# Two layers of a graph network on one core: direct gather tiles counted by phase, and a last node chunk that covers one tile

## The chip, the cores and the metric

The kernel runs on one core of a Trainium2 chip. The metric is the device time of one launch in microseconds (us), median of several runs. A core has five engines with a queue of instructions each: TensorE (PE in the profile, its weight loads PEld), VectorE (DVE), ScalarE (ACT), GpSimd (POOL) and SyncE (SP). SP, ACT and POOL also issue DMAs; the profile names their issuing queues SPq, ACTq and POOLq. Engines wait for each other on semaphores.

## The reference

6250 nodes with 96 features, 106250 edges sorted by destination (each node's self loop among them), 32 features per edge. In short:

```python
h = relu(layernorm(x))
# layer 0, over edges: messages and gates, summed by destination
e   = concat(h[src], edge_attr)
msg = gelu(e @ mW1 + mb1) @ mW2 + mb2
g   = sigmoid(gelu(e @ gW1 + gb1) @ gW2 + gb2)
agg = segment_sum(msg * g, dst)
x   = x + layernorm(h + gelu(concat(h, agg) @ uW1 + ub1) @ uW2 + ub2)
h = relu(layernorm(x))
# layer 1, over edges: a mean and a maximum by destination
mean = segment_sum(h[src], dst) / degree
out1 = batch_norm(h @ W_self1 + mean @ W_neigh1)
hp   = relu(h @ W_pool + b_pool)
out2 = batch_norm(h @ W_self2 + segment_max(hp[src], dst) @ W_neigh2)
x = x + leaky_relu(out1 + out2)
```

## The kernel before

**Tiles, groups, chunks.** Edges are cut into 832 tiles of 128, four tiles to a group, so 208 groups (`NG`). Nodes are cut into 13 chunks (`NCH`) of 512, each four tiles of 128. The thirteenth chunk holds 106 of the 6250 nodes, all in its first tile, and before the change every chunk stage handles all four of its tiles (or its 512 columns).

**Stages**, in order of time: `prepare` (chunks: layernorm, product with the first weights, rows of 192 floats stored to `table0` in DRAM); edge phase 0 (`edges0`, groups: the source rows are gathered from `table0`); `update` (chunks: the rest of layer 0, layernorm, rows of 193 floats stored to `table1`); `self_part` (chunks: one product); edge phase 1 (`edges1`, groups: rows gathered from `table1`, summed and scanned for the maximum); `outs` (chunks: layer 1's products and the statistics of batch norm); `finish` (chunks: normalization and the store of the result).

**How rows are gathered.** A group's four tiles come by one indirect DMA each, issued by POOL (`gather0`, `gather1`; L642 and L691): POOL spends about a microsecond on each. In some groups the fourth tile comes another way, as a *direct tile*: 64 of its rows by single DMAs issued on SP's queue and 64 on ACT's (`fetch_direct`, L401). For that a queue first loads up to 24 row addresses into registers (L397) and then issues one DMA for each row. `DIRECT` lists the groups with a direct tile: 33 of 208, spread evenly, in both edge phases alike. The rows of the n-th direct tile are spread over the steps from `DIRECT[n-1]-2` to `DIRECT[n]-3`, so a tile with six steps has 10 or 11 rows per step on each queue, one with seven has 9 or 10.

**What orders the work.** Each engine's queue is a hand-written loop; a step of it serves one group (or chunk), and within a step of SP the order is: indices for POOL every fourth group (L450), addresses for a later direct tile once per tile (L458), in phase 1 a mask for two groups at every even group (`load_masks`, L533), and then the step's direct rows. A mask is a broadcast load into `stream`, two halves in turn. DVE's scan over a group (L1320) waits for that group's mask, and the transposes of its result on PE (L1050), the evacuation on ACT (L835) and the picks on PE (L1030) stand behind it. POOL may gather group `at` once PE has summed group `at-4` (a ring of four groups of rows, the wait on `rows_added` or `rows_summed`). PE's sums of phase 1 are L1062, the transposes of gathered rows L1042.

**The start.** SP loads the nodes of the direct tiles (`direct_nodes`, L430) behind the first two pieces of x; POOL turns them into byte offsets for both tables (L614) ahead of its part in `prepare` (L624, L629).

## Time and profile before

| | |
|---|---|
| Median of 3 runs | 2248.56 us (2240.7 to 2249.3) |
| The profiled execution's own time | 2247.22 us |
| Its span, first to last instruction | 2245.4 us |
| PE busy, DVE busy, POOL busy | 73%, 72%, 72% of the span |
| ACT busy | 25% |
| TensorE clock granted, mean | 0.926 |
| Indirect gathers on POOL, each phase | 797 |
| Single-row DMAs on SP's queue, both phases | 2 x 2122 |
| Single-row DMAs on ACT's queue, both phases | 2 x 2112 |

Busy shares are averages over stages that differ in what limits them, and instructions that issue DMAs or load registers are not counted as busy: SP has no busy time at all in this page, and ACT's 25% leaves out its 4224 DMA issues. POOL's indirect gathers are counted.

### The profile page before, as it was taken

The numbers are of one execution on the slowest core, as the hardware profiler recorded it, in microseconds if no ns is written. First come the engines' busy times: TensorE is split into PE (matmuls) and PEld (weight loads), VectorE is DVE, ScalarE is ACT, GpSimd is POOL, SyncE is SP. The second block draws the span as 40 slices with busy tenths as digits, with TensorE's granted clock in tenths as the row PEclk, the third lists the DMA queues.
The fourth block names the chain that finished last, engine by engine and source line by source line (L and its number), as shares of the span: only waits on it lengthen the run. The fifth ranks groups of instructions, "written<-read, shape, count | busy, mean of one in ns | idle before, by whom it ended". The sixth has DMA issues, their size and how long they took to land.

```text
span 2245.4 us, 53497 instructions
## 1 busy us (share of the span) xinstructions
PE 1642.3 (73%) x9097; PEld 1210.7 (54%) x9097; DVE 1619.0 (72%) x7012; ACT 571.2 (25%) x1744; POOL 1608.5 (72%) x1725
## 2 busy tenths in 40 slices
PE   6787787777777877778776667666776667676775
PEld 4454454444454554545555656655665656565652
DVE  6666666666666766667757877777887778777787
ACT  5222222222222222222642222222222222222212
POOL 4777777777777777774757777777777777777744
PEclk8999999999999999999879998999889988989886
DMA  6333333333333333332134555554554445454531
GB/s 211 97 97 95 97 98 97 98 98 98 98 97 99 98 98 92 98 98 71 52 100 119 126 124 122 126 126 120 123 125 124 119 122 124 120 125 123 120 97 65
DMA packets 151525, 243.41 MB, mean 108 GB/s; under 512 B 57608, under 2 KB 106769, under 8 KB 151185
## 3 DMA queue, kind: packets, MB, share of 16 engines
q0 software_dynamic: 76512, 157.21, 28.7%
q1 hardware_dynamic: 65788, 79.37, 12.0%
q10 hardware_dynamic: 8885, 3.42, 0.8%
q14 instruction: 264, 2.16, 0.3%
q8 instruction: 76, 1.25, 0.2%
HBM read 226.49 MB, written 13.26 MB: 107 GB/s over the span
## 4 chain that ended last, share of the span: by engine, by line
ACTq 24%; DMA 17%; issue 16%; DVE 16%; PE 9%; SPq 9%; ACT 7%; POOL 2%; DVEq 1%; POOLq 0%
ACTq L401 17%; DMA rows<-table,indices 13%; ACTq L397 6%; SPq L401 6%; DVE edge_work L1195 4%; DVE sum_feat L1223 3%; DMA stream<-same_dst 3%; ACT edge_work L774 2%; POOL rows L691 2%; PE ps L1030 2%; SPq L397 2%; ACT tanh L765 2%; PE ps L1042 1%; ACT ends L835 1%; DVE onehot L1214 1%
## 5 line engine op out<-in xcount | busy, mean ns | idle before, releaser
L691 POOL DMA_INDIRECT rows<-table,indices x797 | 755.8, 948 | 271.6 <-issue 258.0
L642 POOL DMA_INDIRECT rows<-table,indices x797 | 755.9, 948 | 253.3 <-issue 253.0
L835 ACT ACTIVATE ends<-ps,is_end 128x96 f32<-128x96 f32 x832 | 215.7, 342 | 790.9 <-PE ps L1050 359.6
L1320 DVE TENSOR_TENSOR_SCAN scanned<-stream,ps 96x512 f32<-96x512 f32 x208 | 252.4, 1214 | 196.6 <-issue 104.2
L931 PE MATMUL ps<-onehot,edge_work 128*97 128x128 f32 x1664 | 230.4, 283 | 204.3 <-DVE sum_feat L1223 192.5
L1214 DVE TENSOR_SCALAR onehot<-ps,dst_rel,gate 128x128 f32<-128x128 f32 x832 | 337.6, 406 | 45.1 <-DVE gate L1204 41.2
L931 PEld LDWEIGHTS ps<-onehot,edge_work 128*97 128x97 f32 x1664 | 194.4, 167 | 316.7 <-issue 278.6
L1030 PE MATMUL ps<-onehot,ends 128*96 128x128 f32 x1664 | 256.0, 303 | 120.5 <-ACT ends L835 89.2
L920 PE MATMUL ps<-w_edge,stream 128*128 128x384 f32 x832 | 311.3, 497 | 6.1 <-ACT edge_work L777 5.0
L1299 DVE TENSOR_SCALAR onehot<-ps,dst_rel 128x128 f32<-128x128 f32 x832 | 282.0, 339 | 33.3 <-PE ps L1062 31.3
L1062 PE MATMUL ps<-onehot,rows 128*97 128x128 f32 x1596 | 242.5, 299 | 78.9 <-DVE onehot L1299 78.2
L1030 PEld LDWEIGHTS ps<-onehot,ends 128*96 128x96 f32 x1664 | 215.9, 181 | 150.9 <-ACT ends L835 112.1
L1195 DVE CUSTOM_DVE_ANT_0 edge_work<-edge_work,ps 128x96 f32<-128x96 f32 x832 | 161.5, 249 | 145.4 <-ACT edge_work L774 141.6
L1062 PEld LDWEIGHTS ps<-onehot,rows 128*97 128x97 f32 x1596 | 205.8, 182 | 97.4 <-DVE onehot L1299 96.5
L774 ACT ACTIVATE edge_work<-ps 128x384 f32<-128x384 f32 x208 | 102.2, 491 | 574.4 <-issue 498.5
L1223 DVE TENSOR_TENSOR sum_feat<-sum_feat,ps 97x128 f32 x832 | 231.5, 278 | 2.8 <-PE ps L931 1.0
L1313 DVE TENSOR_TENSOR max_feat<-max_feat,ps 96x128 f32 x832 | 230.9, 278 | 1.3 <-DVE max_feat L1313 0.3
L1307 DVE TENSOR_TENSOR sum_feat<-sum_feat,ps 97x128 f32 x832 | 228.6, 275 | 0.4 <-issue 0.2
L920 PEld LDWEIGHTS ps<-w_edge,stream 128*128 128x128 f32 x832 | 157.5, 196 | 125.9 <-issue 45.3
L1042 PE MATMUL ps<-ident,rows 128*96 128x128 f32 x798 | 141.8, 304 | 103.2 <-DMA rows<-table,indices 99.6
L938 PE MATMUL ps<-rows,ident 128*128 128x384 f32 x416 | 178.5, 512 | 0.2 <-DMA rows<-table,indices 0.2
L1042 PEld LDWEIGHTS ps<-ident,rows 128*96 128x96 f32 x798 | 95.3, 139 | 127.8 <-DMA rows<-table,indices 121.7
(127 smaller groups left out, 1593.2 us busy)
## 6 DMA issues: line engine op xcount, KB each, us to landing
stream<-same_dst SPq DMA_DIRECT2D x104, 384.0 KB
direct_rows<-table SPq DMA_DIRECT2D x2122, 0.8 KB
direct_rows<-table SPq DMA_DIRECT2D x2122, 0.8 KB
direct_rows<-table ACTq DMA_DIRECT2D x2112, 0.8 KB
direct_rows<-table ACTq DMA_DIRECT2D x2112, 0.8 KB
rows<-table,indices POOLq DMA_INDIRECT x1594
stream<-in_edge_attr_t SPq DMA_DIRECT2D x52, 256.0 KB
table<-rows SPq DMA_DIRECT2D x13, 386.0 KB, 3.4
```

The costliest lines, as they stand in the source:

```text
L401: engine.dma_start(direct_bytes[to:to + 1, n % 2, 0:width], table_bytes[phase][0:1, bass.ds(nodes[kind][i % PER_LOAD], width)])\
L642: nc.gpsimd.indirect_dma_start(rows[:, slot, j * ROW0:(j + 1) * ROW0], None, table0[:, :], bass.IndirectOffsetOnAxis(ap=indices[:, at % (4 ...
L691: nc.gpsimd.indirect_dma_start(rows[:, slot, j * ROW1:(j + 1) * ROW1], None, table1[:, :], bass.IndirectOffsetOnAxis(ap=indices[:, at % (4 ...
L920: last = nc.tensor.matmul(ps[:, 2 * (slot % 2) + j, 0:2 * ROW0], stream[:, at // QUAD % 4, at % QUAD * P:(at % QUAD + 1) * P], w_edge[:, 2 ...
L931: last = nc.tensor.matmul(ps[0:D + 1, 4 + slot % 2, j * P:(j + 1) * P], msg[:, slot % 2, j, :], onehot[:, slot % 2, j, :], start=True, sto ...
L1030: last = nc.tensor.matmul(ps[0:D, 6 + slot % 2, j * P:(j + 1) * P], ends[:, slot % 2, j, :], onehot[:, slot, j, :], start=True, stop=True)
L1042: last = nc.tensor.transpose(ps[0:D, slot % 2, j * P:(j + 1) * P], tile1(at, j)[:, D + 1:ROW1], ident[:, :])
L1062: last = nc.tensor.matmul(ps[0:D + 1, 4 + slot % 2, j * P:(j + 1) * P], tile1(at, j)[:, 0:D + 1], onehot[:, slot, j, :], start=True, stop= ...
L1214: last = nc.vector.tensor_scalar(onehot[:, slot % 2, j, :], columns_ps, dst_rel[:, bass.ds(at * GROUP + j, 1)], gate[:, slot % 2, j:j + 1] ...
L1223: nc.vector.tensor_tensor(window, window, ps[0:D + 1, 4 + slot % 2, j * P:(j + 1) * P], ALU.add)\
L1299: last = nc.vector.tensor_scalar(onehot[:, slot, j, :], columns_ps, dst_rel[:, bass.ds(at * GROUP + j, 1)], None, ALU.is_equal)
L1320: nc.vector.tensor_tensor_scan(scanned[:, slot % 2, :], stream[0:D, slot, :], ps[0:D, slot % 2, :], 0.0, ALU.mult, ALU.max).then_inc(scan_ ...
```

## The change

It has two parts. First, the number of direct tiles becomes a number per phase: 33 in phase 0 as before, 31 in phase 1. The list of phase 1 is spread anew, so its direct tiles stand at other groups: of the steps between them 16 are seven groups long and 15 six, where before 4 were seven and 29 six. `direct_nodes` and `direct_offsets` hold phase 0's rows from partition 0 and phase 1's from partition 64; they are loaded by two DMAs in place of one, POOL waits for both, and waits once more for its two multiplications. Second, `tiles(at)` is 1 for the thirteenth chunk and 4 for all others, and every chunk stage uses it: loops over tiles run once, and operations over 512 columns (or 384) cover 128 (or 96). In `edges1` the three tiles of `self_part`'s first product that hold no node are left out.

```diff
+TILES = -(-N // P)
-N_DIRECT = 33
-DIRECT = [LEAD + (NG - 4 - LEAD) * (n + 1) // N_DIRECT for n in range(N_DIRECT)]
+N_DIRECT = (33, 31)
+DIRECT = [[LEAD + (NG - 4 - LEAD) * (n + 1) // count for n in range(count)] for count in N_DIRECT]
+SECOND = 64
...
+def tiles(at):
+    return TILES - 4 * at if isinstance(at, int) and at == NCH - 1 else 4
+
+def columns_of(at):
+    return bass.ds(at * CHUNK, P * tiles(at))
+
-def tiles_gathered(at):
-    return GROUP - (2 if at == NG - 1 else 1 if at in DIRECT else 0)
+def tiles_gathered(at, phase):
+    return GROUP - (2 if at == NG - 1 else 1 if at in DIRECT[phase] else 0)
...
-            sp.dma_start(direct_nodes[:, :], src_direct).then_inc(nodes_loaded, 16)
+            for phase in range(2):
+                count = N_DIRECT[phase]
+                sp.dma_start(direct_nodes[SECOND * phase:SECOND * phase + count, :],
+                             src_direct[N_DIRECT[0] * phase:N_DIRECT[0] * phase + count, :]).then_inc(nodes_loaded, 16)
...
-            pool.wait_ge(nodes_loaded, 16)
+            pool.wait_ge(nodes_loaded, 32)
             for phase, width in enumerate((ROW0, ROW1)):
-                nc.gpsimd.tensor_scalar(direct_offsets[:, phase, :], direct_nodes[:, :], 4 * width, None, ALU.mult)\
+                used = slice(SECOND * phase, SECOND * phase + N_DIRECT[phase])
+                nc.gpsimd.tensor_scalar(direct_offsets[used, :], direct_nodes[used, :], 4 * width, None, ALU.mult)\
                   .then_inc(offsets_made, 1)
+            pool.wait_ge(offsets_made, 2)
...
-                for j in range(tiles_gathered(at)):
+                for j in range(tiles_gathered(at, 1)):
                     nc.gpsimd.indirect_dma_start(
                         rows[:, slot, j * ROW1:(j + 1) * ROW1], None, table1[:, :],
...
-                    sp.dma_start(tile_rows(table1)[:, bass.ds(at * 4, 4), :],
-                                 out_rows[:, slot, :].rearrange("p (t f) -> p t f", f=ROW1))\
+                    sp.dma_start(tile_rows(table1)[:, bass.ds(at * 4, tiles(at)), :],
+                                 out_rows[:, slot, 0:tiles(at) * ROW1].rearrange("p (t f) -> p t f", f=ROW1))\
...
-                    for j in range(4):
+                    for j in range(tiles(at)):
                         last = nc.tensor.matmul(ps[:, 6 + slot % 2, j * D:(j + 1) * D],
                                                 h_feat[:, bass.ds(at * CHUNK + j * P, P)],
                                                 w_pool[:, :], start=True, stop=True)
...
-                    chunk = x_nodes[:, bass.ds(at * 4, 4), :]
-                    nc.gpsimd.tensor_tensor(chunk, chunk, y_tile[:, slot, :, :], ALU.add).then_inc(finish_added, 1)
+                    chunk = x_nodes[:, bass.ds(at * 4, tiles(at)), :]
+                    nc.gpsimd.tensor_tensor(chunk, chunk, y_tile[:, slot, 0:tiles(at), :], ALU.add)\
+                      .then_inc(finish_added, 1)
```

All other chunk operations change in the way of the last four pieces.

SP's queue in phase 1, from the mask for groups 74 and 75 (`stream<-same_dst`) to that for 78 and 79. Before, the rows of a direct tile (`direct_rows<-table1`, xN is N DMAs) and the register loads (`TENSOR_LOAD`) between the masks are:

```order
L533 DMA stream<-same_dst 96x1024
L401 DMA direct_rows<-table1 1x772 x14
L397 TENSOR_LOAD direct_src
L401 DMA direct_rows<-table1 1x772 x8
L450 DMA indices<-in_src_lanes 128x16
L533 DMA stream<-same_dst 96x1024
L401 DMA direct_rows<-table1 1x772 x10
L458 DMA direct_src<-direct_offsets 1x16x8
L401 DMA direct_rows<-table1 1x772 x6
L397 TENSOR_LOAD direct_src
L401 DMA direct_rows<-table1 1x772 x5
L533 DMA stream<-same_dst 96x1024
```

The same stretch of SP's queue after the change:

```order
L550 DMA stream<-same_dst 96x1024
L415 DMA direct_rows<-table1 1x772 x9
L475 DMA direct_src<-direct_offsets 1x16x8
L415 DMA direct_rows<-table1 1x772 x9
L467 DMA indices<-in_src_lanes 128x16
L550 DMA stream<-same_dst 96x1024
L415 DMA direct_rows<-table1 1x772 x3
L411 TENSOR_LOAD direct_src
L415 DMA direct_rows<-table1 1x772 x16
L550 DMA stream<-same_dst 96x1024
```

Between two masks stood 22 and 21 rows with a register load each; now 18 and 19, with one register load in the two stretches together.

PE's queue at the end of `update`, where the rows of chunks eleven and twelve (counted from zero, so twelve is the last) are transposed (`ps<-ident,rows`) and multiplied with the pool weights, up to `self_part`. Before:

```order
L981 MATMUL ps<-ident,rows 96x128 x4
L997 MATMUL ps<-w_pool,h_feat 128x96 x4
L981 MATMUL ps<-ident,rows 96x128 x4
L997 MATMUL ps<-w_pool,h_feat 128x96 x4
L1011 MATMUL ps<-h_feat,w_self 96x512 x6
```

After the change:

```order
L1007 MATMUL ps<-ident,rows 96x128 x4
L1023 MATMUL ps<-w_pool,h_feat 128x96 x4
L1007 MATMUL ps<-ident,rows 96x128
L1023 MATMUL ps<-w_pool,h_feat 128x96
L1037 MATMUL ps<-h_feat,w_self 96x512 x6
```

The last chunk's four transposes and four products have become one each. On POOL the indirect gathers of phase 1 go from 797 to 799; those of phase 0 stay at 797, at the same groups.

## Rows read from the trace of the kernel before

**Rows 1.** Busy time by stretch: the two edge phases.
```profile
core 0: us, PE busy (x) PEld busy (x) DVE busy (x) ACT busy (x) POOL busy (x), PEclk, DMA share, GB/s
45.00:1054.00 1009.00, 791.89 (x3390) 498.36 (x3390) 682.48 (x3797) 244.55 (x625) 755.94 (x797) 0.97 0.37 96
1147.00:2171.00 1024.00, 706.14 (x5109) 620.93 (x5107) 793.58 (x2695) 229.44 (x893) 755.58 (x797) 0.91 0.50 121
```

**Rows 2.** POOL's waits: line, releaser, us in total, times, longest.
```profile
POOL rows L691 <- issue: 258.0, 795, 2.4
POOL rows L642 <- issue: 253.0, 796, 10.1
```

**Rows 3.** POOL in order of time, phase 1: start, us, [idle before].
```profile
1168.22 0.95 POOL L691 DMA_INDIRECT rows<-table,indices  x1 [0.30 <-issue]
...
1329.96 0.95 POOL L691 DMA_INDIRECT rows<-table,indices  x1 [0.30 <-issue]
...
1782.33 0.95 POOL L691 DMA_INDIRECT rows<-table,indices  x1 [2.01 <-issue]
```

**Rows 4.** Waits of SP's queue from 1500 to 1900 us, all of them.
```profile
SPq L533 <- DVE scanned L1320: 1.2, 4, 0.4
SPq L458 <- PE ps L1062: 0.4, 1, 0.4
```

**Rows 5.** SP's queue in order of time, three masks of phase 1.
```profile
1706.36 0.57 SPq L533 DMA_DIRECT2D stream<-same_dst  x1
...
1767.83 0.57 SPq L533 DMA_DIRECT2D stream<-same_dst  x1
...
1868.32 0.32 SPq L533 DMA_DIRECT2D stream<-same_dst  x1
```

**Rows 6.** SP's queue, masks around a direct tile with seven steps.
```profile
1630.27 0.32 SPq L533 DMA_DIRECT2D stream<-same_dst  x1
...
1656.01 0.42 SPq L533 DMA_DIRECT2D stream<-same_dst  x1
```

**Rows 7.** DVE in order of time, one scan of phase 1.
```profile
1776.82 1.22 DVE L1320 TENSOR_TENSOR_SCAN scanned<-stream,ps 96x512 f32<-96x512 f32 x1 [2.82 <-issue]
```

**Rows 8.** POOL in order of time: the first gather of each phase.
```profile
45.02 1.23 POOL L642 DMA_INDIRECT rows<-table,indices  x1 [10.08 <-issue]
...
1146.76 1.11 POOL L691 DMA_INDIRECT rows<-table,indices  x1 [13.36 <-DMA table<-rows]
```

**Rows 9.** Chain of waits at the end of prepare: start, us, what.
```profile
37.88 2.60 PE ps L888 x16
```

**Rows 10.** Chain of waits at the end of update.
```profile
1127.48 1.18 ACT y_tile L789 x3
...
1138.13 0.87 PE ps L981 x4
1139.02 0.70 DVE h_feat L1253
...
1139.76 2.04 PE ps L997 x8
1141.82 0.50 ACT rows L810
```

**Rows 11.** Groups by line and shape: busy us, mean ns of one, idle before.
```profile
L1313 DVE TENSOR_TENSOR max_feat<-max_feat,ps 96x128 f32 x832 | 230.9, 278 | 1.3 <-DVE max_feat L1313 0.3
...
L1334 DVE TENSOR_TENSOR sum_feat<-ps,h_feat 96x512 f32<-96x512 f32 x13 | 8.8, 678 | 4.5 <-PE ps L1083 4.5
...
L721 POOL TENSOR_TENSOR x_nodes<-x_nodes,y_tile 128x384 f32<-128x384 f32 x7 | 7.0, 998 | 5.7 <-DVE y_tile L1374 5.5
```

**Rows 12.** Chain of waits at the start of the kernel.
```profile
1.66 4.40 DMA direct_nodes<-in_src_direct
```

**Rows 13.** PE in order of time: the same eight matmuls at either clock.
```profile
1710.99 1.11 PE L1030 MATMUL ps<-onehot,ends 128*96 128x128 f32 x8 [1.22 <-ACT h_feat L839]
...
1726.81 2.02 PE L1030 MATMUL ps<-onehot,ends 128*96 128x128 f32 x8 [3.43 <-ACT ends L835]
```

More of the change, by code:

```diff
@@ L84, in walk_edges, with landed, direct_in_work @@
         body(Step(s // RING, s % RING, RING, NG))
-def tiles_gathered(at):
-    return GROUP - (2 if at == NG - 1 else 1 if at in DIRECT else 0)
-def landed(at):
-    return 16 * sum(tiles_gathered(g) for g in range(at % RING, at + 1, RING))
-def direct_in_work(at):
-    n = next((n for n, group in enumerate(DIRECT) if at < group - LEAD), None)
+def tiles(at):
[4 more added lines that the diff above has]
+    return GROUP - (2 if at == NG - 1 else 1 if at in DIRECT[phase] else 0)
+def landed(at, phase):
+    return 16 * sum(tiles_gathered(g, phase) for g in range(at % RING, at + 1, RING))
+def direct_in_work(at, phase):
+    n = next((n for n, group in enumerate(DIRECT[phase]) if at < group - LEAD), None)
     if n is None:
         return None
-    first = DIRECT[n - 1] - LEAD if n else 0
-    return n, at - first, DIRECT[n] - LEAD - first
+    first = DIRECT[phase][n - 1] - LEAD if n else 0
+    return n, at - first, DIRECT[phase][n] - LEAD - first
 def share(rows, step, steps):
@@ L378, in fetch_direct @@
             at = step.item()[0]
-            work = direct_in_work(at)
+            work = direct_in_work(at, phase)
             if work is None:
@@ L393, in fetch_direct @@
                         if n >= 2:
-                            wait(engine, (rows_added, rows_summed)[phase], DIRECT[n - 2] + 1)
+                            wait(engine, (rows_added, rows_summed)[phase], DIRECT[phase][n - 2] + 1)
                         hold(engine, sp_passed if engine is nc.sync else act_passed)
@@ L640, in gather0 @@
                 hold(pool, pool_passed)
-                for j in range(tiles_gathered(at)):
+                for j in range(tiles_gathered(at, 0)):
                     nc.gpsimd.indirect_dma_start(
@@ L689, in gather1 @@
                 hold(pool, pool_passed)
-                for j in range(tiles_gathered(at)):
+                for j in range(tiles_gathered(at, 1)):
                     nc.gpsimd.indirect_dma_start(
@@ L787, in update @@
                     wait(act, update_x_added, at - 1)
-                    for j in range(4):
+                    for j in range(tiles(at)):
                         last = nc.scalar.activation(y_tile[:, slot % 2, j, :], h_tile[:, slot % 2, j, :], ACT.Identity,
@@ L800, in update @@
                     wait(act, update_stored[slot], turn * 16)
-                    for j in range(4):
+                    for j in range(tiles(at)):
                         last = nc.scalar.activation(out_rows[:, slot, j * ROW1:j * ROW1 + D],
@@ L818, in self_part @@
                 wait(act, self_product, at + 1)
[L819 removed]
+                nc.scalar.activation(self_feat[0:D, columns_of(at)], ps[0:D, slot, 0:P * tiles(at)], ACT.Copy)\
                   .then_inc(self_kept, 1)
@@ L877, in prepare @@
                     wait(pe, prep_copied, at - 1)
-                    for j in range(4):
+                    for j in range(tiles(at)):
                         last = nc.tensor.transpose(ps[0:D, slot, j * P:(j + 1) * P],
@@ L886, in prepare @@
                     wait(pe, prep_evac, at - 1)
-                    for j in range(4):
+                    for j in range(tiles(at)):
                         last = nc.tensor.matmul(ps[:, 2 + 2 * slot + j // 2, (j % 2) * ROW0:(j % 2 + 1) * ROW0],
@@ L979, in update @@
                     wait(pe, update_copied, at - 1)
-                    for j in range(4):
+                    for j in range(tiles(at)):
                         last = nc.tensor.transpose(ps[0:D, 4 + slot % 2, j * P:(j + 1) * P],
@@ L987, in update @@
                     wait(pe, update_residual, at - 1)
-                    for j in range(4):
+                    for j in range(tiles(at)):
                         last = nc.tensor.matmul(ps[:, 2 + slot % 2, j * D:(j + 1) * D], u_chunk[:, slot % 2, j * P:(j + 1) * P],
@@ L995, in update @@
                     wait(pe, update_evac, at - 1)
-                    for j in range(4):
+                    for j in range(tiles(at)):
                         last = nc.tensor.matmul(ps[:, 6 + slot % 2, j * D:(j + 1) * D],
@@ L1092, in finish @@
                     wait(pe, finish_leaky, at - 1)
-                    for j in range(4):
+                    for j in range(tiles(at)):
                         last = nc.tensor.transpose(ps[:, 6 + slot, j * D:(j + 1) * D],
@@ L1102, in _, with moments @@
             nc.vector.memset(w_edge[:, :, :], 0.0).then_inc(edge_weights_zero, 1)
-            def moments(of, to, slot, done, ready):
+            def moments(at, of, to, slot, done, ready):
                 hold(dve, dve_passed)
-                for j in range(4):
+                for j in range(tiles(at)):
                     nc.vector.bn_stats(stats[:, slot, j, :], of(j)).then_inc(done[0], 1)
@@ L1110, in moments @@
                 hold(dve, dve_passed)
-                for j in range(4):
+                for j in range(tiles(at)):
                     last = nc.vector.bn_aggr(to[:, slot, j, :], stats[:, slot, j, :])
```

141 lines of the change are left out of this document (73 added, 68 removed).

## The prediction, made before the changed kernel had run

> **What bounds the kernel now.** I read the busy times by stretch first [rows 1]. The two edge phases take 1009 and 1024 of the span's 2245.4 us, so the kernel is these two. POOL runs 797 gathers in each and is busy 756 us in both, yet the second is 15 us longer. POOL's waits say why [rows 2]: 253.0 us of idle time at the gathers of phase 0, of which 10.1 is one wait for `prepare`, so 242.9 over 795 gathers, 0.3055 each. That is the plain gap between two gathers, as POOL in order of time shows it: [0.30] before each, and from 1168.22 to 1329.96, 129 gathers on, 1.254 us per gather [rows 3]. Phase 0 therefore runs at POOL's own pace from end to end. In phase 1 the same wait sums to 258.0 over 795 gathers: 258.0 − 242.9 = **15.1 us of real stalls**, such as the [2.01] before the gather at 1782.33 [rows 3].
>
> What releases them is named "issue", so I followed it back. POOL waits for PE's sums four groups earlier; PE stood behind its transposes of a scanned group; and DVE's scan at 1776.82 had idled 2.82 us [rows 7] for the mask that SP issued at 1767.83 [rows 5], 9.0 us before. A late mask is either issued late or slow to land. SP's queue from 1500 to 1900 us waits for 1.2 + 0.4 us in all [rows 4]: it works without a pause. From 1706.36 to 1868.32 it issues 16 masks' worth, 10.1 us for each pair of groups, in a stretch whose direct tiles have six steps [rows 5]; around a tile with seven steps three pairs take 25.7 us, 8.6 each [rows 6]. POOL, at 1.254 us per gather, needs for six groups with one direct tile 23 gathers, 28.8 us or 9.6 a pair, and for seven groups 27, 33.9 us or 9.7 a pair. So SP's issue is slower than POOL wherever direct tiles are six apart (29 of 33) and faster where they are seven apart. Over the phase: SP 29 × 3 × 10.1 + 4 × 3.5 × 8.6 = 999 us against 775 × 1.254 = 972 for POOL. SP falls 27 us behind; the lead of the ring of groups takes up part of it and 15.1 show as stalls.
>
> **Direct tiles in phase 1.** Phase 0 keeps its 33 tiles at the same groups, with POOL as its bound: no change. In phase 1, 15 tiles have six steps and 16 seven. SP's work becomes 15 × 3 × 10.1 + 16 × 3.5 × 8.6 = 936 us, POOL's 777 × 1.254 = 974: SP is now 38 us ahead and has to wait. A six-step tile still loses 3 × (10.1 − 9.6) = 1.5 us, but a seven-step one regains 3.5 × (9.7 − 8.6) = 3.9, and the two alternate, so the loss never adds up to a stall. What is late next is POOL itself, as in phase 0. I take all 15.1 us as won. The price is two more gathers, 2 × 1.254 = 2.5. Net **−12.6**; the bounds are +2.5 (every stall stays) and −12.6 (none does). I take the far end because SP's row is nearest to it: a queue with 1.6 us of waiting in 400 [rows 4] is the limit by itself.
>
> The Trainium skill, page "DMA: Bandwidth & Descriptors", section "Issuing engines are not separate DMA queues", speaks against this: what an issuing engine spends on a DMA is by that page usually small beside the transfer itself. By that rule, taking issue work off SP would give nothing and this term would be +2.5. The trace disagrees in the two rows named: SP's queue hardly waits [rows 4], and the DMA engines are busy for a share of 0.50 [rows 1].
>
> **Start.** The chain of waits begins with the load of `direct_nodes`, 4.40 us from 1.66 on [rows 12]. A second load is issued behind it on SP, which takes 0.32 to 0.57 us by the masks [rows 5], and POOL has one wait more, at most a gap such as 0.30 [rows 3]: **+0.8**. The bounds are 0 (POOL waits 10.08 us for the table at 45.02 anyway [rows 8]) and +4.4, a whole load behind the first. The loads queued behind it on SP move by the same half microsecond, and these have `prepare` to land in. The Trainium skill, same page, section "Why a DMA increments its semaphore by 16 and not by 1", has a DMA run on the largest number of engines up to 16 that divides its slowest dimension: 11 for 33 rows and one for 31. By that rule the second load would be the slower one and the start nearer its upper bound, an estimate from that page; no row here shows it.
>
> **The last chunk: prepare.** Its end is on the path, since POOL's first gather waits for the table [rows 8]. The chain there has 2.60 us of PE L888 x16, eight records for each of chunks eleven and twelve [rows 9]. Six of the 16 go: 6 × 0.163 = 1.0. The evacuation behind them shrinks as a 512-column one does in [rows 10, 11], 0.70 to about 0.28, and the last ACT piece by half of 0.50: **−1.7**, between −1.0 (PE alone) and −2.4 (if four transposes such as the 0.87 in [rows 10] count too).
>
> **The last chunk: update.** POOL's first gather of phase 1 waits 13.36 us for the last store of `table1` [rows 8], so the chain at the end of `update` is the path too. On it the last chunk has [rows 10]: ACT's three further pieces of `y_tile`, 1.18 us, which go except for some 0.1; the transposes L981, 0.87 to a quarter, −0.65; the copy L1253, 0.70 to the 0.28 of a 128-column operation [rows 11], −0.42; the products L997, 2.04 to a quarter, −1.53; and ACT's L810, half of 0.50, −0.25. That is −3.9; for a store of a quarter of the bytes I add an estimated −0.5: **−4.4**. It is −2.8 if ACT's pieces and the store turn out to be covered, −5.0 if the stages ahead of them gain as well. `self_part`'s last chunk also shrinks, and so do the three pieces left out of `edges1`; these I cost at nothing. POOL fills its ring of four groups while PE does `self_part`, so PE's first sums are not what POOL waits for. Without that cover it would be a gain of at most 1.3 us.
>
> **The last chunk: outs and finish.** In `outs` two DVE operations of 678 ns become ones of 278 [rows 11]: **−0.8**. In `finish` POOL's last addition goes from 998 ns to about a quarter [rows 11]: **−0.7**. Either is 0 if another chunk ends last.
>
> **Sum.** 0.8 − 1.7 − 4.4 − 12.6 − 0.8 − 0.7 = −19.4. It is made against the profiled execution's own time, 2247.22, giving 2227.8; the median of the runs shown lies 1.3 above that, and on its scale the time is 2248.56 − 19.4 = **2229 us**.
>
> **Rivals.**
> *The stalls stay* (chance 0.18). The mask is late because it, or the rows of the direct tiles, take long to land and not because SP issues them late. For it: 9.0 us lie between the mask's issue and its scan [rows 5, 7], and the DMA share of phase 1 is the higher one [rows 1]. Against it: SP's saturated queue [rows 4]. The sum loses 15.1: −4.3, **2244**; with half of the stalls left, 2237.
> *The node edits do nothing* (0.12). The stages end by something that the last chunk's width does not touch, the landing of the last store above all, and POOL's first gathers stay where they are. For it: gathers wait for "DMA table" [rows 8], and only PE's, DVE's and ACT's pieces are known to shrink. Against it: those pieces stand in the chain one behind the other [rows 10]. Phase 1 and the start are left, −12.6 + 0.8 = −11.8: **2237**.
> *PE becomes the bound* (0.04), slower than before. TensorE's granted clock falls to 1.2 GHz after idle time: eight matmuls take 2.02 us after 3.43 us idle, 1.11 otherwise [rows 13], 1.8 times as long. PE's 706 us over 208 groups are 3.4 us a group at a mean of 0.91 [rows 1], about 3.2 at the full clock and 5.8 at half; POOL needs 799 × 1.254 / 208 = 4.8. So a group at half clock costs 1.0 us. Phase 1's 0.91 means half clock in about 18% of 1024 us, some 38 groups. Once POOL and SP no longer lag, PE idles at other places; with 19 more such groups the whole gain of 19.4 is gone, from there on the kernel is slower, and with 38 more, twice today's, it takes 2229 + 38 = **2267**. Against it: the long idle times come from late masks, which get rarer.
>
> **How the numbers follow.** The main case has the remaining 0.66. Its own range is 2221 to 2236. At best the start costs 0 and prepare and update stand at their upper ends: −21.5, 2227, less the half dozen microseconds by which the fastest run before lies under the median (2240.7). At worst the start costs 4.4 and update gives 2.8: −14.2, 2234, and 2 us of stalls are left. The range given, **2220 to 2240**, adds the second rival and that half of the first that keeps only part of the stalls; outside lie about 0.15 above and 0.05 below. A measurement of this kernel can tell about 0.5%, 11 us, from no change, so below 2237.3 counts as faster: the main case and most of the cases near 2237, **0.78**; no change **0.18**; slower only by PE's clock, **0.04**.
>
> **What would show it.** POOL's waits at the gathers of phase 1 should sum to 0.3055 × 797 = 244 us, and SP's queue should wait for DVE's scans for tens of microseconds in that phase: if it still waits for next to nothing and POOL's sum stays near 258, the SP step is wrong. If SP waits and POOL's sum is still high, landing was the cause. POOL's first gathers should start at 45.0 + 0.8 − 1.7 = 44.1 and at 1146.8 − 0.9 − 4.4 = 1141.5; the load of the second part of `direct_nodes` should land half a microsecond behind the first. The granted clock of phase 1 should be 0.91 or above. Wrong is the prediction as a whole if phase 1 still takes over 1020 us, or phase 0 other than 1009.

## The result, and the profile after

Four runs of the changed kernel have a median of 2221.09 us (2216.68 to 2228.46), four of the kernel before 2244.97 us (2240.7 to 2249.3). The ratio is **0.9882** (95% interval 0.9861 to 0.9904), a gain of 26 us by the ratio and 24 by the medians, where 19.4 were forecast. Later rounds give 0.9888 (0.9875 to 0.9902). Faster was right and the gain was undersized: the ratio times the four runs' median before is 2218.5 us, just under the range that began at 2220, and the median itself lies just inside it.

The profiled execution of the changed kernel took 2228.46 us, the slowest of its four, with a span of 2226.6 us. Its phases, to be read against [rows 1]:

```profile
core 0: us, PE busy (x) PEld busy (x) DVE busy (x) ACT busy (x) POOL busy (x), PEclk, DMA share, GB/s
45.00:1054.00 1009.00, 795.09 (x3397) 500.04 (x3398) 683.94 (x3800) 244.58 (x625) 754.21 (x797) 0.97 0.37 97
1142.00:2152.00 1010.00, 703.65 (x5097) 612.27 (x5098) 806.15 (x2690) 229.57 (x891) 755.91 (x799) 0.92 0.49 124
```

Phase 1 has two gathers more and takes 14 us less. POOL's waits (line, releaser, us in total, times, longest), to be read against [rows 2]:

```profile
POOL rows L661 <- issue: 251.6, 796, 8.9
POOL rows L710 <- issue: 243.0, 796, 0.3
```

The longest wait between two gathers of phase 1 is now 0.3 us where it was 2.4: no stall is left. SP's queue over the whole of phase 1, of which [rows 4] showed a piece, waited before:

```profile
SPq L533 <- DVE scanned L1320: 11.9, 14, 5.2
SPq L458 <- PE ps L1062: 10.8, 7, 3.7
```

And in the changed kernel, on the same two lines:

```profile
SPq L475 <- PE ps L1088: 62.0, 26, 5.5
SPq L550 <- DVE scanned L1346: 25.3, 20, 10.9
```

So far it went as forecast. POOL's first gathers, against [rows 8], did not:

```profile
45.09 1.23 POOL L661 DMA_INDIRECT rows<-table,indices  x1 [8.93 <-issue]
...
1146.58 1.11 POOL L710 DMA_INDIRECT rows<-table,indices  x1 [10.90 <-DMA table<-rows]
```

Both stand where they stood (45.02 and 1146.76), and 44.1 and 1141.5 were forecast. The pieces at the end of `update` did shrink, against [rows 10] (start, us, what):

```profile
1141.18 0.23 PE ps L1007
...
1141.43 0.30 DVE h_feat L1279
...
1141.77 0.76 PE ps L1023 x2
...
1142.55 0.26 ACT rows L834
```

What they gave was lost ahead of them, and the granted clock differs there. From 1085 to 1105 us it was 0.92 in the profile before and 0.69 in this one (the kernel before first; columns as above):

```profile
1085.00:1105.00 20.00, 18.11 (x97) 12.23 (x96) 15.10 (x78) 13.78 (x36) 13.27 (x19) 0.92 0.26 81
```
```profile
1085.00:1105.00 20.00, 19.29 (x77) 12.66 (x77) 12.65 (x69) 11.59 (x31) 11.01 (x15) 0.69 0.19 61
```

PE ran at half clock, 1.2 of 2.4 GHz, for some 9 us longer there. Whether that belongs to the change needs more profiles.

A table of the span by POOL's gathers, for pairs of executions (us; "between" is from the end of phase 0's last gather to phase 1's first, "tail" from the end of the last gather to the end):

```
                 first    phase 0   between  phase 1  stalls  tail    span     gather
                 gather   gathers            gathers  in it                    period
before            45.02    999.12   102.61   1014.09  15.1    84.57   2245.4   1.254
before, again     44.94    999.07   102.46   1016.45  17.3    83.60   2246.5   1.254
changed           45.09    997.21   104.28    999.51   0.1    80.55   2226.6   1.251
changed, again    44.63    996.60    98.43    999.03   0.1    78.54   2217.2   1.251
```

Phase 0 has no edit and is 2.2 us shorter in both changed profiles, as each gather took 1.251 us in place of 1.254. Over both phases that is about 4.5 of the 24.0 us by which the two changed profiles are shorter on average; whether it belongs to the change is asked below.

### The profile page after: what moved, and what is told of

Its sections match the earlier page's. It is cut to its first block, busy times and chain, and to the rows that moved or that the text cites. A ratio compares the mean times of both kernels' runs of the same rounds, so it can differ in the third digit from the quotient of the medians.

```text
span 2226.6 us, 52872 instructions
## 1 busy us (share of the span) xinstructions
PE 1639.1 (74%) x9064; PEld 1202.6 (54%) x9064; DVE 1622.8 (73%) x6994; ACT 565.7 (25%) x1732; POOL 1604.9 (72%) x1727
## 3 DMA queue, kind: packets, MB, share of 16 engines
q1 hardware_dynamic: 64732, 78.40, 11.8%
## 4 chain that ended last, share of the span: by engine, by line
DMA 26%; ACTq 22%; DVE 15%; issue 13%; PE 12%; ACT 6%; POOL 4%; DVEq 1%; POOLq 0%
DMA rows<-table,indices 25%; ACTq L415 16%; ACTq L411 6%; DVE edge_work L1221 4%; DVE sum_feat L1249 4%; POOL rows L710 3%; PE ps L1068 3%; ACT edge_work L798 2%; ACT tanh L789 2%; PE ps L1088 2%; DVE onehot L1240 1%; PE ps L1056 1%; PE ps L1076 1%; PE ps L957 1%; ACT ends L860 1%
## 5 line engine op out<-in xcount | busy, mean ns | idle before, releaser
L710 POOL DMA_INDIRECT rows<-table,indices x799 | 755.9, 946 | 254.5 <-issue 243.0
L1056 PE MATMUL ps<-onehot,ends 128*96 128x128 f32 x1664 | 245.9, 294 | 86.5 <-ACT ends L860 60.3
L1056 PEld LDWEIGHTS ps<-onehot,ends 128*96 128x96 f32 x1664 | 206.9, 176 | 121.0 <-ACT ends L860 84.3
L1088 PEld LDWEIGHTS ps<-onehot,rows 128*97 128x97 f32 x1600 | 213.8, 187 | 21.5 <-DVE onehot L1325 20.5
L1068 PEld LDWEIGHTS ps<-ident,rows 128*96 128x96 f32 x800 | 86.8, 135 | 245.5 <-DMA rows<-table,indices 237.0
```

The lines of the kernel that those rows point to most:

```text
L710: nc.gpsimd.indirect_dma_start(rows[:, slot, j * ROW1:(j + 1) * ROW1], None, table1[:, :], bass.IndirectOffsetOnAxis(ap=indices[:, at % (4 ...
L1056: last = nc.tensor.matmul(ps[0:D, 6 + slot % 2, j * P:(j + 1) * P], ends[:, slot % 2, j, :], onehot[:, slot, j, :], start=True, stop=True)
L1068: last = nc.tensor.transpose(ps[0:D, slot % 2, j * P:(j + 1) * P], tile1(at, j)[:, D + 1:ROW1], ident[:, :])
L1088: last = nc.tensor.matmul(ps[0:D + 1, 4 + slot % 2, j * P:(j + 1) * P], tile1(at, j)[:, 0:D + 1], onehot[:, slot, j, :], start=True, stop= ...
```

## The experiments

Eighteen runs were made, three of them repeats of a kernel. The ratios are to the kernel before, with 95% intervals; "..." in an edit stands for lines left out, which carry the same change to the places that use it. The first four split the change and repeat both kernels.

**The phases alone.** All chunk stages cover four tiles.

```diff
-TILES = -(-N // P)
+TILES = NT
```

> 31 direct tiles in phase 1 and two loads of their nodes, but all chunk stages cover four tiles. Theory 1 (SP's issue time makes the stalls; the node edits are worth what the prediction says, and the profile of the changed kernel hides update's part by a longer stretch at half clock): stalls 15.1 go, two gathers cost 2.5, the start costs 0.8 to 1.8, and the drain behind the last gather gains 2.2 as in the profile: -13 to -14 us, ratio 0.994. Theory 2 (the node edits move nothing before phase 1, and the whole change of 24 us comes from phase 1): -22 us, ratio 0.990. POOL's idle time at the gathers of phase 1 is about 244 us by both.

Measured: 0.9933 (0.9916 to 0.9951), −15 us. Stalls 0.1 us, tail 80.66 us against 84.57 and 83.60. The first gather stands at 46.86 us, 1.9 later than before: with no shorter `prepare` to hide it, the second load shows its whole price. POOL waits 5.2 us for the nodes (4.2 before) and then for its own multiplications. The semaphore of the loads shows why: the one of 33 rows raises it eleven times as it lands, the one of 31 rows once, last of all, at 7.03 us (6.06 us with one load before). The time is theory 1's. Both theories let the stalls go, so this run does not test whether SP's issue time makes them.

**The chunks alone.**

```diff
-N_DIRECT = (33, 31)
+N_DIRECT = (33, 33)
```

> 33 direct tiles in both phases, the last chunk covers one tile, the nodes still come by two loads. Theory 1: prepare -1.7, update -4.4, outs and finish -1.5, start +0.8 to +1.8: -6 to -7 us, ratio 0.997, and POOL's stalls in phase 1 stay at about 15 us. Theory 2 (node edits move only outs and finish): 0 to -1 us, ratio 1.000, and the first gather of phase 1 stands where it stood.

Measured: 0.9964 (0.9952 to 0.9977), −8 us; the stalls are there, 17.7 us; the first gathers stand at 44.67 and 1141.73 us, the tail is 81.43. Theory 1's time again. The two parts add up to 23 us, the whole change to 25.

**Both kernels once more.**

> The changed kernel itself, for a second profile and more rounds. Theory 1: -20 to -21 us, ratio 0.991, with update about 4 us shorter than in the first profile of it wherever PE's stretch at half clock is as short as before. Theory 2: -24 to -26 us, ratio 0.989, with update as long as in the first profile.

> The kernel before itself, for a second profile. Theory 1: ratio 1.000; what differs between its two profiles is the stretch of update at half clock and the period of the gathers (1.251 or 1.254 us), some 2 to 8 us together. Theory 2: the two profiles agree within 2 us, and update and the gathers have the same lengths.

Measured: 0.9888 (0.9875 to 0.9902) and 0.9998 (0.9988 to 1.0008). In its second profile the changed kernel's `update` is 5.9 us shorter than in its first, with the granted clock at 1.00 from 1085 to 1105 us. Over the ten profiles of this study with a last chunk of four tiles (those here and of the kernels below) "between" has a mean of 103.8 us (102.5 to 105.6), over ten with one tile 100.3 (97.4 to 104.3): the edit is worth **3.6 us** on average, less than the profiles of one kernel differ by. The clock is not shown to set that difference: both profiles of the changed kernel have 52 us at half clock between the two phases' gathers, at other places. So the time of the changed kernel was theory 2's, and its shorter `update` theory 1's. The two profiles of the kernel before agreed within 2 us, as theory 2 had it, in the period of the gathers (1.251 or 1.254 us) too; whether that is chance went into later runs.

**Rows moved from SP to ACT, and back.** The kernel before, in phase 1 with 52 rows on SP and 76 on ACT, then with 68 and 60.

```diff
-SP_ROWS, ACT_ROWS, PER_LOAD, EARLY = 64, 64, 24, 3
+SP_ROWS, ACT_ROWS, PER_LOAD, EARLY = (64, 52), (64, 76), 24, 3
...
```

> The kernel before, but in phase 1 each direct tile has 52 of its rows on SP's queue and 76 on ACT's (64 and 64 before); tiles, gathers and transfers are the same. Theory 1 (SP's issue time makes the stalls): twelve rows of about 0.41 us less for SP in each tile, 4.9 us against the 1.5 us by which a six-step tile falls behind: the stalls of 15 to 17 us vanish, POOL's idle time at the gathers of phase 1 falls from 259 to 243 us, the kernel gains 15 to 18 us, ratio 0.993. Theory 2 (ACT's issue of direct rows delays its evacuations, and PE with them): twelve rows more for ACT, stalls grow by tens of us, ratio above 1.01. Theory 3 (the landing of masks or rows): as many transfers, stalls stay, ratio 1.000.

> The reverse: 68 rows on SP's queue and 60 on ACT's in phase 1. Theory 1: four rows or 1.6 us more for SP in each of 33 tiles, 54 us over the phase, nearly all of it as stalls: phase 1 takes 1060 to 1070 us, the kernel about 2300. Theory 2: stalls shrink from 16 to under 10 us, the kernel about 2240. Theory 3: no change, 2248.

Measured: 1.0458 (1.0433 to 1.0484) with 52 and 76, and one run of 2249.65 us with 68 and 60. Only theory 2 foresaw the first, only theory 3 the second, and none both. With 52 rows SP waits 320 us over phase 1, no scan waits for a mask any more, and yet phase 1 has 124 us of stalls, as PE now waits for ACT (1160 to 2140 us, of a phase that lasts to 2268):

```profile
PE ps L1030 <- ACT ends L835: 201.3, 92, 4.6
PE ps L1030 <- ACT h_feat L839: 72.8, 34, 4.3
```

So ACT had too little room for twelve rows and a fourth register load. With 68 rows on SP phase 1 took 1019 us instead of the 1060 to 1070 that SP's own issue time asked for: 2254 row issues took SP 526 us in all, as 2122 had in the kernel before (525). So a part of SP's time before was not its own work. That spoke against theory 1, but both runs change two queues at once.

**Twelve rows fewer on one queue alone.** The kernel before with 52 and 64 rows, and with 64 and 52. In both, DVE clears one column of `direct_rows` at the start.

```diff
-SP_ROWS, ACT_ROWS, PER_LOAD, EARLY = 64, 64, 24, 3
+SP_ROWS, ACT_ROWS, PER_LOAD, EARLY = (64, 64), (64, 52), 24, 3
...
```

> The kernel before, but in phase 1 SP issues only 52 of its 64 rows of each direct tile; ACT keeps 64. Twelve rows of each direct tile are left out and keep older values. Theory 1 (SP's issue makes masks late and the late masks make the stalls): DVE's idle time ahead of scans that ends with SP's issue falls from over 100 us to under 10, POOL's stalls from 15 to 17 us to under 2, and the drain behind the last gather by 2 to 3: -17 to -20 us, ratio 0.992. Theory 2 (ACT's issue delays the evacuations): ACT has as much to issue as before, stalls stay above 12 us, ratio 0.999. Theory 3 (what counts is both queues' rows together): stalls vanish here and with twelve rows fewer on ACT alike.

> The kernel before, but in phase 1 ACT issues only 52 of its 64 rows of each direct tile; SP keeps 64. Twelve rows of each direct tile are left out and keep older values. Theory 1: SP's queue is as full as before, masks are as late, DVE still idles about 100 us ahead of scans, stalls stay above 12 us, ratio 0.999. Theory 2: the evacuations are on time, stalls vanish, ratio 0.992. Theory 3: stalls vanish as with twelve rows fewer on SP.

Measured: 0.9905 (0.989 to 0.992) and 0.9906 (0.9891 to 0.9921). The stalls are 0.1 us in both. DVE's idle time ahead of the scans for which the profile names no releaser ("issue"), in the kernel before, with fewer rows on SP, and with fewer on ACT (1147 to 2140 us):

```profile
DVE scanned L1320 <- issue: 104.2, 52, 3.5
```
```profile
DVE scanned L1321 <- issue: 1.6, 2, 0.9
```
```profile
DVE scanned L1321 <- issue: 0.5, 1, 0.5
```

That these waits are for the masks shows in the masks' semaphores. A mask raises its semaphore 16 times as it lands, and for 68 of the 104 masks of the kernel before all 16 are recorded singly: 46 of their scans start 0.1 us or less after the last of them, and none of 63 in the changed kernel (median 5.3 us). So late masks are the cause next to the stalls, as theory 1 says. But rows taken from **ACT** bring the masks of **SP** on time, with SP's 64 rows untouched. Theories 1 and 2 fall as they stand, theory 3 is left: something that both queues use is short.

It shows in the trace as a delay between a row's issue and the start of its packet. Matching the n-th row issued on ACT's queue with the n-th row packet of that queue, and each mask with its 96 packets, gives for phase 1 (medians; us):

```
                        DMAs on      us per DMA  row: issue   mask: issue to  POOL's
                        SP and ACT   (phase/DMAs) to packet   last packet     stalls
before                  4416         0.2294      5.77         7.38            15.1
before, again           4416         0.2300      5.84         7.48            17.3
chunks alone            4416         0.2295      5.76         7.42            17.7
SP 68, ACT 60           4416         0.2306      2.55         4.10            20.5
changed                 4158         0.2402      1.70         3.40             0.1
phases alone            4158         0.2400      1.77         3.48             0.1
12 fewer on SP          4020         0.2477      1.67         3.39             0.1
12 fewer on ACT         4020         0.2477      1.15         3.08             0.1
phase 0, before         4378         0.2280      1.06         -                0.0
```

With 33 tiles in phase 1 and 64 rows on each queue, the median row starts nearly 6 us after its issue (5.8 on SP's queue as well), and a mask, issued on SP's queue, is complete 4 us later than in the changed kernel. SP's queue hardly waited [rows 4], and its issues took longer one by one: 31% of its row issues took over 0.24 us in the kernel before, 11% in the changed one. The same 2122 row issues took 525 us in the kernel before and 494 with twelve rows fewer on ACT.

The delay alone doesn't make the stalls. With 68 rows on SP and 60 on ACT it is 2.55 us, 11% of SP's row issues take over 0.24 us, and the stalls are 20.5: there SP, with 132 rows more and 12 us of waiting, issues its masks too late by its own work: 54 of 62 scans start 0.1 us or less after their mask has landed, though a mask lands sooner after its issue. So SP's own work is close to POOL's pace, and in the kernel before two things come on top: its issues are held up, and its masks land late. Why the line is short in that run, with as many DMAs, is open.

Where the line stands, the masks' semaphores tell as well. Medians in us from a mask's issue, over the 62 to 68 masks of each run for which all 16 updates are recorded singly:

```
                     15 of the 16    the 16th
before                   4.14          8.54
before, again            3.89          8.47
SP 68, ACT 60            3.93          5.36
changed                  3.84          4.41
12 fewer on ACT          3.72          4.00
```

One update of 16 is late, the other 15 are not; and of a mask's 96 packets six, one sixteenth, start 5.8 us after the issue or later, the other 90 within 3.3 (medians). A row's DMA raises its semaphore twice, once at its issue and once when it has landed. For the mask issued at 1767.83 us [rows 5] the six late packets start 6.6 to 7.8 us after the issue, one behind the other, and rows of both queues start right before them (6.6) and right after (8.2). From this I take it that every row, of either queue, passes through one and the same of the core's 16 DMA engines, and that the line stands there: an inference, as the profile names no engine of a packet.

**Fewer register loads.** The changed kernel with one load of the nodes, 33 tiles in phase 1, and registers loaded 32 at a time.

```diff
-SP_ROWS, ACT_ROWS, PER_LOAD, EARLY = 64, 64, 24, 3
+SP_ROWS, ACT_ROWS, PER_LOAD, EARLY = 64, 64, 32, 3
...
```

> The changed kernel with one load of the nodes (112 rows), 33 direct tiles in phase 1 again, and registers loaded for 32 rows at a time in place of 24, so two register loads per tile and queue in place of three. Theory 1: a register load of 24 leaves a gap of 2.1 us in SP's queue and one of 16 leaves 1.7, so two of 32 take about 5.0 in place of 5.9: 0.9 of the 1.5 us by which a six-step tile falls behind. Stalls fall below 3 us with 33 tiles, two gathers fewer than the changed kernel, and the start about 1 us earlier: 2 to 4 us below the changed kernel, ratio 0.987 to 0.989. Theory 2: stalls as with 33 tiles before, 15 us, ratio 0.994.

Measured: 0.9993 (0.998 to 1.0007), stalls 20.4 us, row delay 6.36 us. The stalls stayed, as theory 2 says, though the time is 12 us above what it gave. The gaps of the register loads took 23 us less of SP's time; its row issues took about 11 of them back (a mean of 0.354 us from one row to the next, against 0.349), and SP waited 7 us more. With the longest delay of the study the masks are late by their landing.

**What do the queues share?** Rows of 64 bytes; masks to half the partitions; rows described as four pieces. All three are the kernel before otherwise, with as many DMAs (in the first, DVE clears the column as above).

```diff
-                engine.dma_start(direct_bytes[to:to + 1, n % 2, 0:width],
-                                 table_bytes[phase][0:1, bass.ds(nodes[kind][i % PER_LOAD], width)])\
+                part_width = (width, 64)[phase]
+                engine.dma_start(direct_bytes[to:to + 1, n % 2, 0:part_width],
+                                 table_bytes[phase][0:1, bass.ds(nodes[kind][i % PER_LOAD], part_width)])\
```

> The kernel before, but each single-row DMA of phase 1 brings 64 of its 772 bytes; as many DMAs on both queues. The rest of each row is left out. Theory I (both queues share a stage that takes a time per DMA, whatever its bytes): the delay from a row's issue to its packet stays at 5.8 us, masks are complete 7.4 us after issue, stalls stay above 12 us, ratio 0.999. Theory E (the transfer itself is slow: the packets of rows, masks and gathers share engines that are full): the delay falls to 1 to 2 us, masks complete after 3.1 to 3.6 us, stalls below 2 us, ratio 0.991.

Measured: 0.9956 (0.9937 to 0.9974), row delay 6.18 us, mask 7.51 us, stalls 5.3 us. 16% of SP's row issues take over 0.24 us.

```diff
-                sp.dma_start(stream[0:D, 2 * half:2 * half + 2, :].rearrange("p a b -> p (a b)"),
-                             same_dst[2 * pair * CHUNK:2 * (pair + 1) * CHUNK].partition_broadcast(D))\
+                sp.dma_start(stream[0:D // 2, 2 * half:2 * half + 2, :].rearrange("p a b -> p (a b)"),
+                             same_dst[2 * pair * CHUNK:2 * (pair + 1) * CHUNK].partition_broadcast(D // 2))\
```

> The kernel before, but each mask is loaded to 48 of its 96 partitions; the other 48 keep older values. The count of DMAs is the same, the bytes of masks half. Theory I: row delay 5.8 us, stalls above 12 us, ratio 0.999. Theory E: half of the masks' packets go, delay 1 to 2 us, stalls below 2 us, ratio 0.991.

Measured: 0.9986 (0.9977 to 0.9995), row delay 6.22 us, mask 7.06 us, stalls 13.5 us.

The delay does not fall with the bytes of rows or masks, as theory I says. Two thirds of the stalls go with short rows, which it did not expect; with them the issues of SP are held up less, though the delay stays. The place is theory E's all the same: in both runs one of a mask's 16 updates is late (8.8 and 8.9 us, the other 15 by 4.1 and 3.5), and with half the packets three of 48 are. That a time per DMA makes the line there is argued, not shown.

```diff
+                pieces = (1, 4)[phase]
-                engine.dma_start(direct_bytes[to:to + 1, n % 2, 0:width],
+                engine.dma_start(direct_bytes[to:to + 1, n % 2, 0:width].rearrange("a (k w) -> a k w", k=pieces),
...
```

> The kernel before, but each single-row DMA of phase 1 is described as four pieces of 193 bytes in place of one of 772; rows, bytes and DMAs are the same. Theory I: delay and stalls as before, 5.8 us and 15 to 17 us, ratio 1.000 or somewhat more if four pieces cost the stage more than one. Theory E, where a row's packet always falls to one and the same engine: four pieces spread over four, delay 1 to 2 us, stalls below 2 us, ratio 0.992. The Trainium skill, page DMA: Bandwidth & Descriptors, section Why a DMA increments its semaphore by 16 and not by 1, has a transfer of one piece run on the lowest-numbered engine alone, which is what theory E would need.

> The changed kernel with one load of the nodes, 33 direct tiles in phase 1, and rows in four pieces there: the version that theory E points to. Theory E: two gathers fewer than the changed kernel at no stall, 2.5 us below it, and 1 us at the start: 2218 to 2221, ratio 0.988. Theory I: the stalls of 33 tiles are back, ratio 0.997 to 1.000.

Measured: 1.0005 (0.9994 to 1.0016) and 0.9967 (0.9955 to 0.9979), stalls 18.2 and 16.6 us. The packets in the trace still have 772 bytes, so the edit did nothing, and these two runs tell nothing of what four pieces would do. Rows spread over several engines stay the untested remedy.

**How many tiles it bears.** One load of the nodes, with 32 tiles in phase 1, and then with 35 in phase 0 as well.

```diff
-N_DIRECT = (33, 31)
+N_DIRECT = (33, 32)
...
```

> The changed kernel with one load of the nodes (96 rows) and 32 direct tiles in phase 1. Theory I (the two queues share a stage that takes about 0.228 us per DMA in phase 1): 66 rows per queue and tile count no more than that in all 4287 DMAs x 0.228 = 978 us against 998 of POOL's pace: no backlog, row delay below 3 us, POOL's stalls below 2 us, one gather fewer, so 2 us below the changed kernel with the start counted: ratio 0.988. Where the stage is slower than that, a delay near 5.8 us and stalls of several us, ratio 0.991.

> The same with 35 direct tiles in phase 0 in place of 33. Theory I: phase 0 issues 4378 + 256 = 4634 DMAs in 994 us, 0.2146 us for each, below the 0.2277 at which phase 0 ran with 33 tiles without a backlog and below the 0.228 of phase 1's full stage: row delay in phase 0 rises from 1.06 us to over 5, and phase 0 takes 4634 x 0.228 = 1057 us less what is waited for now, so at least 20 us more than 997; ratio 0.997 or above. If phase 0's stage is faster (its loads are smaller than masks), no delay, two gathers fewer, ratio 0.987.

Measured: 0.9875 (0.9854 to 0.9896), median 2220.52 us, for 32 in phase 1: no stall, row delay 3.25 us, half way and above the 3 us that theory I allowed. It is the lowest ratio of the study, though not apart from the changed kernel's by their intervals. With 35 in phase 0: 1.0084 (1.0067 to 1.01), phase 0 takes 1040 us with 45 us of stalls. That it would cost 20 us or more was right and the reason wrong: the row delay in phase 0 stays at 1.04 us with 4636 DMAs. DVE's wait for ACT's `edge_work` grows from 134 to 174 us, which points to ACT's own issue time; no run changes that alone.

**The period of the gathers.** The changed kernel with `direct_offsets` as wide as before; the changed kernel with one load of 96 rows, twice.

```diff
-        direct_offsets = sb("direct_offsets", [P, P], I32)
+        direct_offsets = sb("direct_offsets", [P, 2 * P], I32)
...
```

> The changed kernel, but direct_offsets takes 1024 bytes of each partition again as before the change (512 after it), so that the tiles allocated behind it stand at their old places. Theory 1 (the period of the gathers, 1.254 us in two profiles of the kernel before and 1.251 in four profiles with the new code, comes from where the tiles lie in SBUF): 1.254 us, the kernel 4.8 us slower than the changed one, ratio to the kernel before about 0.991. Theory 2 (it comes from the program text of POOL or SP): 1.251 us, ratio 0.989.

```diff
-            for phase in range(2):
-                count = N_DIRECT[phase]
-                sp.dma_start(direct_nodes[SECOND * phase:SECOND * phase + count, :],
-                             src_direct[N_DIRECT[0] * phase:N_DIRECT[0] * phase + count, :]).then_inc(nodes_loaded, 16)
+            sp.dma_start(direct_nodes[0:96, :], src_direct).then_inc(nodes_loaded, 16)
...
```

> The changed kernel, but the nodes of the direct tiles of both phases come in one load of 96 rows (33 and 31 rows and copies of others to fill up). Theory 1 (the second load of 31 rows makes the start 1.9 us longer): POOL's first gather stands at 42.7 to 43.2 us in place of 44.6 to 45.1, ratio about 0.988. Theory 2 (the start is longer by the wait for the multiplications): no change of the first gather, ratio 0.989.

> The kernel with one load of 96 rows once more, unchanged. Theory 1 (the period of the gathers belongs to a build): 1.254 us again, where the changed kernel had 1.251 twice. Theory 2 (it falls anew with each loading of a kernel): it can be either, and 1.251 would decide for this. The first gather at about 43.7 us again, 0.5 to 1.4 us earlier than with two loads.

Measured: 0.9902 (0.9884 to 0.9919) with a period of 1.251 us; 0.9894 (0.9877 to 0.991) with 1.254, and the same kernel again 0.9895 (0.988 to 0.991) with 1.251. So the tiles' places don't set it, and neither does the build: one kernel has had both. So nothing ties the shorter period in the two pairs of profiles to the change. One load puts the first gather at 43.69 and 43.91 us, 0.3 to 1.4 earlier than two: less than theory 1 of that run gave, more than theory 2.

## Why the prediction was right or wrong

**The stalls go with 31 tiles: right, for a reason that was wrong in part.** POOL's wait came out at 243.0 us, 244 forecast, and no stall stayed. The step that failed is "a queue with 1.6 us of waiting in 400 is the limit by itself". The prediction read 10.1 us for a pair of groups as SP's own work. ACT's rows made a part of it: with twelve fewer on ACT the same issues of SP took 31 us less, more than the 27 us by which the sum had SP behind POOL, and the stalls went. A queue that never waits on a semaphore can also be held up in its issues, and the rows that I read could not tell these apart; the delay between issue and packet does. A part of the first rival's mechanism holds, masks that land late after their issue, with an end that it did not foresee: fewer rows, on whichever queue, shorten the line. The DMA share of 0.50 [rows 1] that spoke for SP is a mean over 16 engines, and a mean does not show that one of them has a line. The estimate of 38 us of room for SP agreed with what it waited for afterwards (62 + 25) in sign alone.

The page "DMA: Bandwidth & Descriptors" of the Trainium skill, section "Issuing engines are not separate DMA queues", which the prediction held to be contradicted by the trace, says that DMAs from all issuing engines end on the same DMA engines. With that the runs agree: rows on ACT's queue are delayed 5.8 us with 33 tiles while SP's masks are late, and twelve fewer on ACT cure both. Its other half, that issue time is usually small beside the transfer, does not fit rows of 772 bytes if the packet is the transfer: 0.32 us from one issue to the next, and packets of 0.06 us (1.06 us from issue to packet in phase 0).

**Sizes of phase 1 and tail: too small.** −12.6 was forecast for phase 1. The stalls were 15.1 us in the profile I had, 17.3 and 17.7 in the next two with the same loops. And the sum put the tail behind POOL's last gather at nothing: the last groups were late too, and DVE's last scan ended 8.9 and 8.0 us behind that gather in the kernel before, 5.1 in "phases alone", whose tail is 3 us shorter with no edit in it. These two, 2 + 3 us, are the term that was mis-sized. By the ratios the phases alone are worth 15 us where their terms add up to 11.8, and the chunks alone 8 where theirs add up to 6.8. How much of the rest is chance is not known: in the two pairs of profiles about 4.5 us come from the shorter period of the gathers, and the period of the unprofiled executions isn't on record.

**Start, +0.8: too small.** It is 1.9 us in the one profile that shows it alone, inside its bounds; the first gather of the kernels that start as the one before scatters from 44.7 to 45.7 us. The load took 0.8 to 1.0 of it, as forecast; the rest is put down to one wait more and to chunks that began later, which no run separates.

**Prepare, −1.7: a little small.** 46.86 us without the edit, 44.2 to 45.1 with it, −1.8 to −2.7.

**Update, −4.4: 3.6 as a whole, on average.** L1007, L1279 and L834 came as forecast, L1023 took 0.76 us where 0.51 was forecast. From ACT's last piece to the first gather the ten profiles each have means of 4.2 and 3.7 us, so the store gave its −0.5. The term that did not come in this profile is ACT's `y_tile`: the chain now passes through the pieces of the chunk before the last, which take as long as those of [rows 10]:

```profile
1126.81 1.18 ACT y_tile L813 x3
```

The stage's length differs by 5.9 us between two profiles of one kernel, so one pair of profiles could not show the edit.

**Outs −0.8 and finish −0.7: right.** From the first `u_chunk` to `bn_c` 38.17 us became 37.36, from there to the end 27.74 became 26.98 (the means over ten profiles each fall by 0.7 and 0.8).

**The other rivals.** The node edits do nothing: no, −8 us by themselves. PE becomes the bound: no, the granted clock of phase 1 went from 0.91 to 0.92, and PE's waits are for gathered rows.

## What to carry to other kernels

When a queue shows no waits, don't take its issue time for its own work: match issues with packets, and if transfers start late, look which of a wide transfer's completion updates is the late one, and count the DMAs of all queues that feed that engine. A mean share of all DMA engines hides one that is full. To find which of two queues limits, take work away from each alone; moving it from one to the other changes both. And price an edit with several profiles where a stage scatters by as much as the edit is worth.

## What the runs showed of the hardware

The line of small DMAs stood at one sixteenth of the path: in the kernel before 15 of a mask's 16 completion updates came within 4.1 us of its issue, and the 16th at 8.5. The delay of a row's packet in phase 1 was 1.2 to 1.7 us at one DMA of both queues per 0.248 us, 1.7 to 2.0 at 0.240, 3.3 at 0.2325 and 5.8 at 0.2295. The rate alone does not set it: at 0.2306 it was 2.55 us with 68 rows on SP and 60 on ACT, and in phase 0 it is 1.06 us even at 0.228. Phase 1 has masks of 384 KB beside the rows, and halving these didn't lower the delay, nor did rows of 64 bytes. What takes the time there, with row packets of 0.06 us, stays open.

A gather's period was 1.251 or 1.254 us throughout an execution, and either in the same kernel; the gather itself took 0.946 or 0.949 us, with 0.305 us between two.
